# Keys and values of a grouped-query layer computed ahead of the layer, and a new order for the last router steps

### What is the reference?

```python
def _L2_xattn_ref(hidden_states, kv_states, attention_mask, ln1_w, ln2_w, Wq, Wk, Wv, Wo, Wgate, Wup, Wdown):
    h = _rmsnorm(hidden_states, ln1_w)
    kv = _rmsnorm(kv_states, ln1_w)
    q = (h @ Wq).reshape(bsz, q_len, NH, HD).transpose(0, 2, 1, 3)      # NH = 16, HD = 64
    k = (kv @ Wk).reshape(bsz, k_len, NKV, HD).transpose(0, 2, 1, 3)    # NKV = 4
    v = (kv @ Wv).reshape(bsz, k_len, NKV, HD).transpose(0, 2, 1, 3)
    ...
    scores = jnp.einsum('bhqd,bhkd->bhqk', q, k) / math.sqrt(HD)
    ...
    x = jax.nn.silu(x @ Wgate) * (x @ Wup) @ Wdown
    return residual + x
```

```python
def _fuse_moe(x, ln_g, ln_b, rw, rb, fc1_w, fc1_b, fc2_w, fc2_b):
    h = _ln(x, ln_g, ln_b)
    logits = h @ rw.T + rb
    vals, idx = jax.lax.top_k(logits, K)                                # K = 2 of 8
    gates = jax.nn.softmax(vals, axis=-1)
    ...
```

### What was edited?

The keys and values of the grouped layer are no longer computed in its slots. Batches 7 to 15 are computed at the end of the layer-0 loop, behind the router's last TensorE step, kept on chip, and stored to DRAM by GpSimd during the expert block; a sync queue loads them again, eight places deep, during the grouped layer. Batches 0 to 6 are computed at the front of the grouped layer: three ahead of its loop, two after each of slots -2 and -1. The statistics of the context are kept from the cross-attention, so the grouped layer's own input step handles x alone. In its slots the second half of the query projection moves behind the first group of transposes, and the input transposes move ahead of the middle ones.

In the router, the centring of the last three pairs of batches goes from GpSimd to VectorE, a set of four batches is split into two of two, results are taken ahead of new transposes in the late slots, the gates go into the expert block, and before the barrier only the up weights of the first two expert steps and their rows are loaded; the loads of the down weights follow it.

The diff, cut to its core:

```diff
+        kv_dram = nc.dram_tensor("grouped_keys_values", (B - 7, P, 2 * D), F32, kind="Internal").ap()
...
-        wkv2 = view(l2w + 2048, [C, 2 * D])
-        wo2 = view(l2w + 3072, [FC, D])
-        wg2 = view(l2w + 5120, [C, FF])
-        wu2 = view(l2w + 7168, [C, FF])
-        wd2 = view(l2w + 9216, [FC, D])
+        wo2 = view(l2w + 2048, [FC, D])
+        wg2 = view(l2w + 4096, [C, FF])
+        wu2 = view(l2w + 6144, [C, FF])
+        wd2 = view(l2w + 8192, [FC, D])
+        wkv2 = view(l2w + 10240, [C, 2 * D])
+        ctx_scaled = view(l2w + 8192, [2, D])
+        ctx_turned = view(l2w + 8704, [2, C, P])
+        EARLY = 9
+        LATER = B - EARLY
+        RING = 8
+        kv_kept = view(4096, [EARLY, 2 * D])
+        kv_in = view(0, [RING, 2 * D])
...
+            sp.dma_start(wkv2, A["wkv2"].rearrange("(c p) n -> p c n", p=P)).then_inc(ld["wkv"], 16)
...
+            LATE = 27
...
-                    in_c.append(("y", pair_out(t)))
+                    (in_c if router is None or t < LATE else in_b).append(("y", pair_out(t)))
+                if t >= LATE:
+                    turns = [("rx", q) for q in routed("turn", t)]
+                    results = [("re", t)] if has_results(t) else []
+                    in_c += results + turns if t < N + 1 else turns + results
...
+                    def keys_values(n):
+                        if n == 0:
+                            pe.wait_ge(M["p_ok"], N)
+                            pe.wait_ge(M["wkv_ok"], C)
+                            turn_keys(0)
+                        if n + 1 < EARLY:
+                            turn_keys(n + 1)
+                        pe.wait_ge(M["cxT_ok"], n + 1)
+                        for k in range(2):
+                            for c in range(C):
+                                nc.tensor.matmul(S[n % 4][:, k * P:(k + 1) * P], wkv2[:, c, k * P:(k + 1) * P], ctx_turned[:, n % 2, c, :],
+                                                 start=(c == 0), stop=(c == C - 1))
+                        for c in range(C):
+                            ins = nc.tensor.matmul(S[n % 4][:, D:2 * D], ctx_turned[:, n % 2, c, :], wkv2[:, c, D:2 * D],
+                                                   start=(c == 0), stop=(c == C - 1))
+                        ins.then_inc(M["kv_full"], 1)
...
+                        if LATE <= t < N + 1:
+                            routed_results(t)
...
+                        for n in last_keys():
+                            keys_values(n)
...
+                    def ctx_rows(n):
+                        nc.scalar.activation(ctx_scaled[:, n % 2, :], ctxr[:, LATER + n, :], ACT.Copy,
+                                             scale=ctx_rms[:, 0, LATER + n:LATER + n + 1])\
+                            .then_inc(M["cx_ok"], 1)
+
+                    def ctx_turn(n):
+                        act.wait_ge(M["cx_turned"], n + 1)
+                        nc.scalar.activation(ctx_turned[:, n % 2, :, :], S[n % 4][:, 0:D].rearrange("p (c n) -> p c n", c=C), ACT.Copy)\
+                            .then_inc(M["cxT_ok"], 1)
+
+                    def keys_values(n):
+                        if n == 0:
+                            act.wait_ge(M["ctx_rms_ok"], G)
+                            act.wait_ge(M["nd_full"], N)
+                            ctx_rows(0)
+                            ctx_rows(1)
+                            ctx_turn(0)
+                        if n + 1 < EARLY:
+                            ctx_turn(n + 1)
+                        if n + 2 < EARLY:
+                            ctx_rows(n + 2)
+                        act.wait_ge(M["kv_full"], n + 1)
+                        nc.scalar.activation(kv_kept[:, n, :], S[n % 4][:, :], ACT.Copy).then_inc(M["kv_moved"], 1)
...
+                            if q < router.ON_VECTOR:
+                                router.centre(pool, nc.gpsimd, link, q)
+                            elif q + 1 < B // 2:
+                                router.late_rstd(pool, link, q)
+                        if router is not None and t + 1 == router.slots["stats"][-1]:
+                            router.late_rstd(pool, link, B // 2 - 1)
...
+                            if q >= router.ON_VECTOR:
+                                router.centre(dve, nc.vector, link, q)
+                        if t >= LATE:
+                            take_results(t)
...
-                "logits": [26, 26, 28, 28, 32, 32, 34, 36],
+                "logits": [26, 26, 28, 28, 30, 32, 34, 36],
             }
 
-            sets = [(0, 4), (4, 4), (8, 4), (12, 2), (14, 2)]
+            sets = [(0, 4), (4, 4), (8, 2), (10, 2), (12, 2), (14, 2)]
             set_slots = {
-                "rank": [26, 28, 32, 34, 36],
-                "choose": [27, 29, 32, 34, 36],
-                "count": [28, 30, 33, 35, 37],
-                "place": [28, 30, 33, 35, 37],
+                "rank": [26, 28, 30, 32, 34, 36],
+                "choose": [27, 29, 30, 32, 34, 36],
+                "count": [28, 30, 31, 33, 35, 37],
+                "place": [28, 30, 31, 33, 35, 37],
             }
+
+            ON_VECTOR = 5
+            keys_in = {}
...
+                load_up(sp, 0)
                 sp.wait_ge(M["tables"], 2)
                 sp.wait_ge(M["scattered"], 16 * 2 * B)
-                for j in range(2):
-                    load_rows(sp, j)
-
-            def dve_gates(self, dve, link):
+                load_rows(sp, 0)
+                load_rows(sp, 1)
+                load_up(sp, 1)
+
+            def shift(self, dve, link):
...
+                load_down(sp, 0)
+                load_down(sp, 1)
...
+                for n in range(EARLY):
+                    pool.wait_ge(M["y_ok"], 2 * n + 1)
+                    nc.gpsimd.dma_start(kv_dram[n], kv_kept[:, n, :]).then_inc(kv_stored, 16)
+                pool.wait_ge(kv_stored, 16 * EARLY)
...
-        normed_in = view(w2 + 3072, [2, 2, D])
-        normed_inT = view(w2 + 4096, [2, 2 * C, P])
+        normed_in = view(w2 + 3072, [2, D])
+        normed_inT = view(w2 + 4096, [2, C, P])
...
+        KEYS_BEFORE = {-3: [0, 1, 2], -2: [3, 4], -1: [5, 6]}
+        first_scaled = gated[:, 0:4, :].rearrange("p f n -> p (f n)").rearrange("p (k n) -> p k n", k=2)
+        first_turned = gated[:, 4:8, :].rearrange("p (k c) n -> p k c n", k=2)
...
+                for b in range(LATER, B):
+                    if b >= RING:
+                        await_done(sp, "pv1", b - RING)
+                    sp.dma_start(kv_in[:, b % RING, :], kv_dram[b - LATER]).then_inc(ld_kv[b % RING], 16)
...
+                def turn_ctx(b):
+                    pe.wait_ge(M["cx_ok"], b + 1)
+                    if b >= 2:
+                        pe.wait_ge(M["kv_moved"], b - 1)
+                    for c in range(C):
+                        ins = nc.tensor.transpose(S[2 + b % 2][:, c * P:(c + 1) * P], first_scaled[:, b % 2, c * P:(c + 1) * P], ident[:])
+                    ins.then_inc(M["cx_turned"], 1)
+
+                def first_keys_values(b):
+                    if b == 0:
+                        turn_ctx(0)
+                    if b + 1 < LATER:
+                        turn_ctx(b + 1)
+                    pe.wait_ge(M["cxT_ok"], b + 1)
                     for k in range(2):
                         for c in range(C):
-                            ins = nc.tensor.transpose(bank[:, (C * k + c) * P:(C * k + c + 1) * P],
-                                                      normed_in[:, b % 2, k, c * P:(c + 1) * P], ident[:])
-                    ins.then_inc(job_done("at", b), 1)
+                            nc.tensor.matmul(S[2 + b % 2][:, k * P:(k + 1) * P], wkv2[:, c, k * P:(k + 1) * P], first_turned[:, b % 2, c, :],
+                                             start=(c == 0), stop=(c == C - 1))
+                    for c in range(C):
+                        ins = nc.tensor.matmul(S[2 + b % 2][:, D:2 * D], first_turned[:, b % 2, c, :], wkv2[:, c, D:2 * D],
+                                               start=(c == 0), stop=(c == C - 1))
+                    ins.then_inc(M["kv_full"], 1)
...
-                pe.wait_ge(ld["l2"], 16 * 6)
+                for b in KEYS_BEFORE[-3]:
+                    first_keys_values(b)
+                pe.wait_ge(ld["l2"], 16 * 5)
                 for t in range(-2, B + 1):
+                    if t == 0:
+                        pe.wait_ge(M["kv_moved"], LATER)
                     now, before_now, after_now = is_batch(t), is_batch(t - 1), is_batch(t + 1)
                     if now:
                         scores(t)
...
                         rows_out("wo", t - 1, wo2, heads_out)
                     if after_now:
                         queries("qa", t + 1, 0)
-                        queries("qb", t + 1, 1)
                     if now:
                         turn(t, 0)
                     if after_now:
-                        keys_values(t + 1)
+                        queries("qb", t + 1, 1)
                     if now:
```

(93 more changed lines are left out.)

133 lines of the change are left out of this document (84 added, 49 removed).

### What does the profiler show before the change?

One profiled execution on the slowest core, in us unless ns is written; L12 is line 12 of the kernel. 1 busy time (PEld: TensorE's weight loads), 2 busy tenths in 40 slices (PEclk: granted clock), 3 DMA queues, 4 the chain that ended last, 5 costly groups with the idle time before them and its releaser, 6 DMA issues. The chain is left out here.

```text
span 1466.6 us, 34284 instructions
## 1 busy us (share of the span) xinstructions
PE 1294.3 (88%) x13938; PEld 1055.8 (72%) x13938; DVE 673.4 (46%) x1410; ACT 621.5 (42%) x1444; POOL 399.0 (27%) x517
## 2 busy tenths in 40 slices
PE   3899999984499999996888579999999999778997
PEld 1666666663389999995576458888888888655665
DVE  3576777774231000003473356455454453336666
ACT  1444445421244444452412036556455564324442
POOL 5224445146100000003640044324334242142200
PEclk9999999986699999998956789999999999989999
DMA  9900000001589999993700000000000000000000
GB/s 347 417 8 2 2 2 2 2 34 61 199 292 331 325 326 325 334 323 124 265 2 2 2 2 1 2 2 1 1 1 2 2 1 1 1 1 2 17 16 30
DMA packets 83324, 139.67 MB, mean 95 GB/s; under 512 B 5344, under 2 KB 63712, under 8 KB 83040
## 3 DMA queue, kind: packets, MB, share of 16 engines
q1 hardware_dynamic: 78816, 128.07, 24.9%
q0 software_dynamic: 3072, 8.39, 1.6%
q10 hardware_dynamic: 1280, 1.01, 0.2%
HBM read 108.36 MB, written 29.10 MB: 94 GB/s over the span
## 5 line engine op out<-in xcount | busy, mean ns | idle before, releaser
L1344 ACT ACTIVATE w_ca<-scores,fc1b 128x128 f32<-128x128 f32 x312 | 113.9, 367 | 138.4 <-PE scores L1300 118.3
L873 ACT ACTIVATE reg<-scores 128x1024 f32<-128x1024 f32 x96 | 93.1, 1021 | 146.1 <-PE scores L663 145.7
L1300 PEld LDWEIGHTS scores<-reg 128*128 128x128 f32 x1248 | 147.0, 194 | 4.7 <-issue 2.6
L1300 PE MATMUL scores<-reg 128*128 128x128 f32 x1248 | 147.6, 277 | 2.1 <-issue 1.1
L943 DVE TENSOR_REDUCE reg<-scores 128x8 f32<-128x1024 f32 x96 | 113.0, 1219 | 64.4 <-PE scores L653 64.3
L1310 PE MATMUL bank<-reg,w_ca 128*128 128x256 f32 x624 | 141.1, 379 | 0.3 <-DVE small L1358 0.3
L2042 ACT ACTIVATE reg<-reg,mx 128x128 f32<-128x128 f32 x256 | 99.2, 389 | 83.8 <-DVE mx L2222 83.5
L1367 DVE TENSOR_TENSOR reg<-bank,reg 128x256 f32<-128x256 f32 x39 | 16.6, 425 | 239.7 <-PE bank L1310 227.5
L1310 PEld LDWEIGHTS bank<-reg,w_ca 128*128 128x128 f32 x624 | 115.6, 190 | 14.5 <-DVE small L1358 0.3
L2131 POOL TENSOR_TENSOR reg<-reg,rden 128x512 f32<-128x512 f32 x64 | 66.5, 1040 | 210.8 <-DVE rden L2227 210.7
L1958 PE MATMUL scores<-reg 128*128 128x128 f32 x1024 | 122.3, 279 | 0.5 <-ACT reg L2065 0.5
(11 more groups left out here) (258 smaller groups left out, 2288.8 us busy)
## 6 DMA issues: line engine op xcount, KB each, us to landing
reg<-in_fc SPq DMA_DIRECT2D x78, 1024.0 KB, 7.6
expert_rows<-reg SPq DMA_DIRECT2D x36, 480.0 KB, 14.7
reg<-expert_rows SPq DMA_DIRECT2D x39, 128.0 KB, 6.1
expert_rows<-reg SPq DMA_DIRECT2D x39, 128.0 KB, 6.9
xres<-in_x SPq DMA_DIRECT2D x1, 2048.0 KB, 11.6
ctxr<-in_ctx SPq DMA_DIRECT2D x1, 2048.0 KB, 8.4
w_l<-in_w_l SPq DMA_DIRECT2D x2, 1024.0 KB, 11.9
out<-xres SPq DMA_DIRECT2D x8, 256.0 KB, 2.4
```

Source lines behind the costliest of these rows:

```text
L873: ins = nc.scalar.activation(PT2[:, t % 2, 2 * half:2 * half + 2, :, :, :].rearrange("p r s c q -> p (r s c q)"), scores4[:, 2 * half:2 * ...
L1300: ins = nc.tensor.matmul(S[n % 4][:, 0:P], up_w8[j % 2][:, c, f * P:(f + 1) * P], xbT[:, j % 2, c, :], start=(c == 0), stop=(c == C - 1))
L1344: nc.scalar.activation(h1[:, j % 2, f, :], S[n % 4][:, 0:P], ACT.Gelu, bias=fc1b[:, bass.ds(e * FC + f, 1)]).then_inc(M["fc1_free"], 1)
```

### How fast was the old version?

| what | value |
| --- | --- |
| time, median of 3 runs | 1468.69 us (1467.79 to 1472.29) |
| the profiled execution's own time | 1468.41 us |
| its span | 1466.6 us |
| TensorE matmul busy | 1294.3 us, 88% of the span |
| VectorE, ScalarE, GpSimd busy | 673.4, 621.5, 399.0 us |
| mean granted TensorE clock | 0.931 |
| TensorE busy, 340 to 390 us (router's end, experts' start) | 6.41, 0.83, 4.18, 0.00, 2.35 us of each 10 us |
| granted clock there | 0.62, 0.55, 0.50, 0.50, 0.50 |
| TensorE busy, 830 to 880 us (grouped layer's start) | 5.40, 1.87, 7.35, 9.21, 7.29 us of each 10 us |
| TensorE busy, 1000 to 1100 us (grouped layer) | 99.37 of 100 us, granted clock 1.00 |

### Did it help?

Change in run time: +0.53%.

The changed kernel takes 1478.61 us (median of 9 runs, 1474.21 to 1479.83), the kernel before 1469.74 us (median of 10). The ratio, formed from all runs and not from the medians, is 1.0053, with a 95% interval of 1.0041 to 1.0065: slower, where 1447 us was forecast. The profiled execution took 1474.20 us (span 1472.4), so the trace shows 5.8 us of the 8.9 us by which the medians differ.

A forecast was written before the change was run, and what follows sets the result against it. TensorE was taken as the bound in the grouped layer; -24.5 us in slots, +6 at the front, -4 before the experts and +1 for stores sum to -21.5 us, so 1447 us, range 1434 to 1459.

The forecast's parts named there:

- the experts' start: Between router and grouped layer: the experts were expected to start 4 us earlier.
- the router's last product would come about 8 us sooner: End of the router: late order takes row centring off GpSimd, for which TensorE waited 10.7 us; last product about 8 us sooner.
- The nine batches behind the router: Hole of 19.2 us before the experts' first transposes: nine times 2.1 us is 19 us, plus about 5 us clock ramp and start.
- The hope that an earlier last product would hide the overrun: Router to experts: nine batches alone would overrun the hole, but a last product about 8 us sooner helps; experts 4 us earlier.
- The front: Grouped layer's front: seven batches, 14.7 us, partly fill waits in 12.1 us and the start; first scores about 6 us later.
- The slots: Grouped layer, batches 2 to 15: 2.06 us of work removed, about 1.75 us per batch remains, 24.5 us less in all.
- The key and value products: Grouped layer's slots: removing them takes out 1.76 us, from the start of the key products to the next transposes.
- The waits that this laid bare: Grouped layer's slots: third group of transposes waits longer for the copy before it, estimated 0.3 us more.
- the halved input transposes: Grouped layer's slots: half of a group of four transposes goes, estimated at 0.30 us.
- The stores: Expert block: storing the nine results beside the experts' weights may cost 1 us.
- The strongest way to slower: Nine low-clock batches, about 4 us each, and barrier delay experts 20 us; softmax latency takes most gain: 1475 us; slower 0.06.

### Why was the forecast wrong?

The forecast was 1447 us: 24.5 us less in the grouped layer's slots, 6 us more at its front, 4 us less in front of the experts, 1 us for stores. The measured time is 1478.6 us, 0.53% above the kernel before. In the traces the change is 27.3 us worse than forecast: 14.0 us at the experts' start (10.0 us later instead of 4 us earlier, of which 11.7 us stand already at the router's last product), 8.0 us in the slots, 4.3 us at the grouped layer's front; 2.0 us more lie in stretches where no cost of the change is shown, and 1.0 us is won back, as the stores cost nothing that shows.

**The main cause.** The work taken out of the slots came back on the path, not in idle time. The slots gained 16.5 us. Against them stand three costs, read against a kernel with the new router order alone (1464.1 us): 8.3 us by the router's last product, from GpSimd's preparation of roots and weights ahead of the router's first centring (with only that moved, the stretch from there to the last product takes 114.4 us, as with the new order alone, against 124.1 us in the changed kernel); 7.1 us for nine batches that hold the barrier in front of the experts; 10.6 us up to the grouped layer's first scores, for seven batches at its front. Taking each cost out of the changed kernel alone brought it to 1468.3 us (the preparation moved into GpSimd's idle time), 1468.1 us (one batch instead of nine behind the router) and 1469.1 us (one instead of seven at the front); with all three out it took 1454.4 us. Any one of the three taken out makes the change even; the preparation is the one that can go with all the keys still made ahead, and moving it alone gives 0.9992 of the time before.

**The step that failed: the router's last product would come about 8 us sooner.** It came 3.7 us later. The new order by itself does bring it 4.6 us sooner, but the forecast had no term for the preparation. It occupies GpSimd from 242.3 to 250.3 us, directly in the way of the router's first centring, and TensorE loses 8.1 us in that slot, which takes 15.9 us instead of 7.8 us. The forecast looked at what the change took off GpSimd late in the router and not at what it put on it early.

**The nine batches behind the router** were put at 19 us plus 5 us for the start at the low clock, more than the hole of 19.2 us between the last product and the experts. That size was nearly right: they took 21.2 us, some 3.4 us more than nine at the pace of the later ones (1.98 us), the experts started 4.4 us after them, and the gap grew by 6.3 us. The hope that an earlier last product would hide the overrun failed with the step above.

**The front** was put at 6 us; it cost 10.3 us, counted from layer 1's last product to the first scores. The forecast took the 12.1 us between the old front's first transposes and first scores as mostly waiting, into which part of the new work would fall; TensorE waited only 3.3 us of them. Seven batches at about 2.1 us were right in size, but four of them also wait 0.6 to 0.8 us for ScalarE to empty a bank. With one batch instead of seven the front took no longer than before the change. About 3 us come back, as the first slots then run at the high clock.

**The slots** were put at 1.75 us each; they gained 1.11 us (26.44 to 25.33). The key and value products did leave 1.76 us. The waits that this laid bare were put at 0.3 us more; they came to 0.56 us more. And the halved input transposes, put at 0.30 us, gave nothing: with a wait among them, the four input and middle transposes take the same 0.82 us as six took without one. VectorE's rows for the middle transposes are ready 10.8 us after the slot's first score product in both kernels; before, TensorE came 1 us after that, now it comes first. That VectorE sets this limit is read from the trace; putting these rows earlier in VectorE's order took 1485.6 us and could not show it, as the instruction itself then took 1.17 us instead of 0.35 us.

**The stores** beside the experts' weights cost nothing that shows: from the experts' first to their last row transposes it takes 275.6 us before and 275.5 us after.

**The strongest way to slower** had named a late start of the experts by 20 us and softmax waits. Its direction was right, its mechanism half, and that its 1475 us comes near is luck: the start was late by 10 us (15.4 us against the new order alone, over half of it through GpSimd), all but the first two batches behind the router ran at the high clock, and the waits took back about a third of the gain per slot, not most of it.

### What carries over to other kernels?

Work taken off a busy engine gains only as far as it lands in real idle time: price the new place, the engines that prepare for it, and the barrier behind it as carefully as the old place. Small preparation on a side engine is not free when the next instruction in its program feeds the critical path; put it into a gap that the trace shows (here 18.7 us wide, two router steps later). And when filler is taken out of a stretch that an engine fills to 99%, look up how long the other engines' chains have been ready: that slack, as the traces read here, and not the filler's length, bounds the gain.

### What did the runs show of the hardware?

Two of VectorE's instructions with operands in SBUF alone took three times as long beside a GpSimd product. Normalising 128x256 rows took 0.35 us by itself and 1.17 us when it began 0.02 us after a GpSimd product of 1.04 us. The key rotation, which the change feeds from SBUF instead of PSUM, went from 0.41 to 1.26 us in its second half (at 1022.00 us before, at 1012.98 us after); in both kernels a GpSimd product was running, and in the changed one that product itself took 1.13 us instead of 1.04 us. The Trainium skill, page "SBUF — State Buffer", section "Who interferes with whom", states that VectorE and GpSimd share a pair of SBUF ports, which a VectorE instruction needs for a second SBUF input or in a two-port mode, and that the one issued first holds it. The trace agrees for both instructions: the first ends 0.15 us and the second 0.27 us after the GpSimd product that ran when it began.

Between two blocks, the next block's first instruction came 3.8 to 4.3 us after the last engine's last work, at the experts' start in these kernels: 3.8 us after ScalarE's last copy in the changed kernel (392.83 to 396.63), 4.0 us after the sync queue's last load was issued in the kernel with one batch behind the router (387.01 to 390.97). In the kernel before, VectorE started 4.0 us after that queue's last issue (380.72 to 384.72), and TensorE waited on for the rows until 386.66.

Between the router and the experts, where TensorE mostly waits, the kernel before ran at the lower level of the granted clock, 1.2 GHz: 0.50 of the full clock from 360 to 390 us. In the changed kernel the first of the nine batches took 2.08 us for its key products and the later ones 1.06 us.
